# The normalisation of attention's result, with its sums, powers and scaling placed later among the first layer's blocks

**Profile.** The page is one execution under the profiler, slowest core; times in us unless marked ns, Lnnn a source line. Parts: engine busy times, 40 slices in busy tenths (PEclk is TensorE's granted clock), DMA queues, the critical chain, the costliest instruction groups (busy, mean ns, idle before and its releaser), DMA issues. The chain is left out here.

```text
span 2105.9 us, 41895 instructions
## 1 busy us (share of the span) xinstructions
PE 1911.5 (91%) x11812; PEld 1137.0 (54%) x11812; DVE 1450.1 (69%) x3424; ACT 1062.6 (50%) x2554; POOL 706.4 (34%) x753
## 2 busy tenths in 40 slices
PE   6878999999999999999999888898899997999954
PEld 3543434434444434434434366676788876888843
DVE  6778888988988988888988343344377663333354
ACT  2324667667667666666666533343333321344433
POOL 5752441111112322322322125665300056233333
PEclk8876999999999999999999998999999999999987
DMA  3433442221222321322222113333211024222376
GB/s 107 136 113 106 118 123 54 67 63 28 67 65 59 87 77 45 88 76 73 87 67 55 48 48 108 110 96 108 86 61 61 11 100 151 73 91 89 105 260 208
DMA packets 205012, 188.39 MB, mean 89 GB/s; under 512 B 92360, under 2 KB 184824, under 8 KB 204408
## 3 DMA queue, kind: packets, MB, share of 16 engines
q1 hardware_dynamic: 185864, 137.95, 22.8%
q0 software_dynamic: 15888, 46.16, 6.3%
q10 hardware_dynamic: 3168, 3.15, 0.5%
HBM read 117.97 MB, written 86.51 MB: 97 GB/s over the span
## 5 line engine op out<-in xcount | busy, mean ns | idle before, releaser
L1635 DVE TENSOR_REDUCE mx<-ps 128x1 f32<-128x512 f32 (+3 forms) x1536 | 762.7, 549 | 90.1 <-PE ps L843 70.8
L1277 ACT ACTIVATE fbuf<-ps 128x512 f32<-128x512 f32 (+3 forms) x1024 | 460.3, 508 | 241.3 <-PE ps L854 233.4
L839 PE MATMUL ps<-rbuf 72*128 72x512 bf16 (+3 forms) x1536 | 504.5, 336 | 27.9 <-DVE mx L1635 14.9
L854 PE MATMUL ps<-rbuf 75*128 75x512 bf16 (+3 forms) x1536 | 500.9, 333 | 20.5 <-DMA rbuf<-mrows 19.2
L854 PEld LDWEIGHTS ps<-rbuf 75*128 75x128 bf16 x1536 | 149.8, 98 | 331.4 <-ACT fbuf L1277 142.4
L1277 ACT ACTIVATE gbuf<-ps 128x512 f32<-128x512 f32 (+2 forms) x512 | 211.0, 471 | 90.5 <-PE ps L854 79.4
L700 POOL DMA_INDIRECT y_scr<-wstage,bidx x138 | 138.2, 1001 | 294.3 <-ACT wstage L1343 270.5
L693 POOL TENSOR_SCALAR_AFFINE_SELECT gbuf<-gbuf 128x512 f32<-128x512 f32 x96 | 62.2, 648 | 515.6 <-ACT gbuf L1277 515.5
L839 PEld LDWEIGHTS ps<-rbuf 72*128 72x128 bf16 x1536 | 151.2, 98 | 154.9 <-DVE mx L1635 126.5
L869 PE MATMUL ps<-fbuf 128*32 128x512 f32 (+3 forms) x2048 | 229.8, 521 | 2.3 <-issue 0.2
L843 PE MATMUL ps<-maskq,identb 128*128 128x128 bf16 x1024 | 229.1, 224 | 0.0
(11 more groups left out here) (224 smaller groups left out, 3014.1 us busy)
## 6 DMA issues: line engine op xcount, KB each, us to landing
xs_scr<-in_pad SPq DMA_DIRECT2D x16, 1360.0 KB, 6.3
gbuf<-xs_scr SPq DMA_DIRECT2D x138, 136.0 KB, 2.1
rbuf<-q_scr SPq DMA_DIRECT2D x192, 96.0 KB
gbuf<-y_scr SPq DMA_DIRECT2D x16, 1024.0 KB, 6.1
rbuf<-k_scr SPq DMA_DIRECT2D x192, 48.0 KB
q_scr<-gbuf SPq DMA_DIRECT2D x48, 128.0 KB
a_scr<-fbuf SPq DMA_DIRECT2D x64, 64.0 KB, 2.2
gbuf<-a_scr SPq DMA_DIRECT2D x8, 512.0 KB, 4.7
```

Source lines behind the costliest of these rows:

```text
L839: ins = pe.matmul(o, qst[par][0:PROWS, i // 4, m, P * (i % 4):P * (i % 4 + 1)], kst[par][0:PROWS, m % 2, 512 * piece:512 * piece + width], ...
L854: pe.matmul(o, kst[par][0:SROWS, m % 2, P * j:P * (j + 1)], qst[par][0:SROWS, h, m, t0:C], start=True, stop=True).then_inc(b_scores, 1)
L1277: act.activation(prob(s)[:, t0:C], ps[:, s % SRING, t0:C], ACT.Exp, scale=SCALE).then_inc(b_exp, 1)
L1635: dve.tensor_reduce(mx[:, i // 4, piece, n:n + 1], ps[:, SRING + s % SRING, 0:width], AX, ALU.max, negate=True).then_inc(b_maxed, 1)
```

**Starting point.**

- median of 3 runs: 2109.15 us (2099.99 to 2110.27)
- the profiled execution: 2107.66 us, its span 2105.9 us
- TensorE busy, share of the span: 1911.5 us, 91%
- VectorE: 1450.1 us, 69%
- ScalarE: 1062.6 us, 50%
- GpSimd: 706.4 us, 34%
- granted TensorE clock, mean: 0.947 of full speed
- first layer's block phase: from about 1235 to 1504 us of the span
- second layer's block phase: from about 1788 to 2005 us

**Task.**

```
xn = _layernorm(x)                                    # 4096 rows of 256
# attention: 16 heads, each the difference of two causal softmaxes
attn = attn1 - lambda_full * attn2                    # (4, 1024, 16, 16)
rms = jnp.sqrt(jnp.mean(attn * attn, axis=-1, keepdims=True) + EPS)
attn = attn / rms * rms_w * (1.0 - LAMBDA_INIT)
s = attn.reshape(B, T, 256) @ Wo
# mixture of experts, two layers, six experts, two of them for each row
for j in range(2):
    h  = xf @ Wup[e];  h = silu(h @ Wg[e]) * h;  eo = h @ Wdown[e]
    y  = residual + weighted eo + shared expert;  xf = rmsnorm(y) * norm_w[j]
out = x + s * _silu(xf)
```

**Modification.** The same steps of the normalisation are placed at other blocks, and no instruction is added or removed. VectorE's clamp and ScalarE's square stay at block 8c+2. The sums move from 8c+3 to 8c+5, the four power pieces from the scatters of 8c+2 to 8c+5 to those of 8c+6 to 8c+9, the scaling from 8c+7 to 8c+12, which is block 4 of the next group, and the store from 8c+9 to 8c+16. There it stands right behind the norm load of group c+2; the last group's store stands behind the loop.

```diff
+NORM_AT, POWER_AT = (2, 5, 12), 6
@@ SyncE
-                if q % 8 == 1 and q > 8:
-                    store_norm(q // 8 - 1)
+                if q % 8 == 0 and q >= 16:
+                    store_norm(q // 8 - 2)
+            store_norm(NCH - 1)
@@ GpSimd
                 send_out(0, q)
-                c, piece = q // 8, q % 8 - 2
-                if c < NCH and 0 <= piece < 4:
+                c, piece = divmod(q - POWER_AT, 8)
+                if 0 <= c < NCH and piece < 4:
                     norm_power(c, piece)
@@ VectorE
                     rows_index(j, q)
-                    if j == 0 and q // 8 < NCH and q % 8 in (2, 3, 7):
-                        norm(q // 8, (2, 3, 7).index(q % 8))
+                    for part in range(3):
+                        c, at = divmod(q - NORM_AT[part], 8)
+                        if j == 0 and at == 0 and 0 <= c < NCH:
+                            norm(c, part)
```

**After the run.** Run time went down by 1.4%.

The changed kernel takes 2079.07 us, the median of 4 executions (2074.05 to 2083.45), beside 2109.71 us before (4 executions, 2099.99 to 2116.03): a ratio of 0.986, 95% interval 0.981 to 0.990, some 30 us. Measured again, with five executions of it and eleven of the kernel before, it was 2081.47 against 2108.80, ratio 0.986 (0.983 to 0.989). The forecast was 2072, with a range from 2059 to 2091.

What follows compares the result with a forecast made beforehand. The prediction took VectorE's wait for GpSimd's powers, with the clock's fall, as the first block phase's 50.4 us excess over TensorE's floor. Less 12.8 us of remaining stalls, 37.6 us are gained: 2072 us, range 2059 to 2091.

Steps and rivals of the forecast that it cites:

- The bound: First layer's block phase: 50.4 us above TensorE's floor, 31.7 of it stalls from the powers' wait, 18.7 mainly the clock.
- The wait that stays: Scaling in seven groups: still starts 2.99 us after the index before it, leaving 1.70 us of TensorE stall each.
- The clock at zero: TensorE behind the remaining 1.70 us stalls: no fall of the clock, 0 us taken, bounds 0 and 11.6.
- Rival (a): TensorE's clock falls at every remaining stall: 11.6 us more, 2084 us; chance 0.22.
- The rows behind load and store: SyncE's queue, block 8c+4: rows behind norm load and store come 1.85 us late, six times; bounds 0 and 4.55.
- That the two stalls don't add: Powers' wait and late rows hit the same blocks; a group pays only the larger: 12.8 us in all.
- The sum at no cost: VectorE's sum, one block behind the previous group's scaling: costs nothing; without cover, under 1 us a group.
- The eighth group hidden behind the last block: Last group's scaling: its wait is covered because VectorE's next work needs other stages first; otherwise 1.7 us once.
- SyncE's wait: SyncE at the store's new place: the forecast has no term for it waiting on a late scaling.
- rival (d): SyncE's queue becomes the phase's bound: at rows 8 us late, 13.5 us slower, 2124 us; chance 0.03.
- The total: Whole kernel: 37.6 us gained, 2071.6 or 2072 us against the median of the runs shown.

Runs made afterwards that it cites:

- The run with both edits: The changed kernel with sums at 8c+6, scaling at 8c+13 and stores at 8c+15: phase 214.1 us, total 2060.9 us (single execution).
- the kernel with the last group early: The changed kernel with the eighth group's sums behind block 60 and its powers from 60, scaling as it was: 2077.66 us against 2081.47.

**Why the prediction was right, and where it was off.**

**The bound** (powers' wait as the cause of the phase's excess, clock included): right. With the powers replaced the phase is 209.8 us, 49.1 less, and 50.5 us of the total are gone (one execution of each); the prediction had 50.4 above its floor. Its stalls of 31.7 us are 31.6 by the intervals. The remaining 18.7 it called "mainly the clock": the blocks behind the stalls lose 16.0. The floor itself, 208.5, is known only to some microseconds, as the same phase takes 206.2 to 211.7 in the other profiles.

**The wait that stays** (2.99 us after the index, 1.70 of stall): right for the first group to the hundredth, 3.00 and 1.70. It rests on the chain of 15.55 us in the earlier trace rows repeating: in the kernel after the first power starts at 1273.31 and L1788 at 1288.84, 15.53 us later.

**The clock at zero:** right. The phase's clock is 0.99 and the matmul behind the first stall, with TensorE idle for 1.46 us before it, takes 0.47 us. The stalls that are left in the kernel after are mostly shorter than the 1.7 us that was argued about, but with the store at 15 there are five of 1.63 to 1.68, and behind four of them the next interval is 3.26 to 3.34 us (the fifth runs into number 32). Rival (a) fell, with its 2084 only 3 to 5 us from the medians, so the total alone would not have told them apart.

**The rows behind load and store** (1.85 us late, bounds 0 and 4.55): the mechanism was right and sits at the six places named; the size was 0.92 to 1.56, median 1.28. The term that was too large is the adding of three stretches of DMA work: 7.5 us after the load's issue were forecast, 6.7 measured at the first.

**That the two stalls don't add:** right in the main. Their sum in the kernel after is 4.9 + 7.8 = 12.7 us, against 12.8 forecast; that is partly luck, as the late rows cost less and left 0.4 to 0.8 us of the powers' stall in most groups. The store at 8c+15 shows the exchange, 7.8 to 2.7 one way and 3.5 to 8.1 the other. The run with both edits does not confirm it: its gain is about the sum of the single gains.

**The sum at no cost:** off. The step "L1743 is then ready about half a microsecond before TensorE wants it" failed behind a stall: 0.25 to 0.49 us a time, 2.3 in all; the prediction's bound for it, under 1 us a group, holds. The phase is 3.0 us longer than the 221.3 that the sum implied (208.5 + 12.8). These 2.3 us and 1.9 at number 32 would make 4.2; the two forecast stalls are 0.1 less than forecast, and the small losses elsewhere are 1.1 less than in the second layer's phase that served as floor.

**The eighth group hidden behind the last block:** wrong. The step took as cover that VectorE's next work needs TensorE's and ScalarE's first. That cover was there, 2.6 us by the kernel with the last group early, nearly enough for the first group's wait of 2.71. What failed is that the wait was taken to be the same as in the other groups. It is 5.42: with no further block to prepare, VectorE makes the last index 0.56 us after the one before (1469.97 and 1470.53) and not 3.03, so it comes to the scaling 2.5 us earlier. That costs 2.8 us once; "if that cover were missing it would cost 1.7 us once" was too little too. Moving that group's powers earlier gave the 2.8 back in the passage.

**SyncE's wait:** no cost was forecast for SyncE waiting on a late scaling, rightly for the place 8c+16. At 8c+13 the same store has it, 3.8 us at the longest. That is the mechanism closest to rival (d), and even there the phase was 230.0 us, against 258.9 before. (The 2124 of rival (d) should read 2123, by 2109.15 and its own 13.5.)

**The total:** 2.8 in the passage and 3.0 in the phase are 5.8 us, and 2072 with them is 2077.8, beside medians of 2079.1 and 2081.5. The rest, 1 to 4 us, is within what the medians vary by; so is most of the 5.8, so that the account of it rests on the intervals, not on the totals.

**What to carry to other kernels.**

When a wait is split by moving both its producer and its consumer, count the distance between them, not how far each went: here four and five blocks of moving bought one, and moving the consumer alone by two, with the store behind it, left no wait. Then follow every instruction that was queued with them, the transfers above all: a store behind a load, both ahead of a small load that is due, made it late by about as much as the stall that was left. And look at the last group by itself; where the loop runs out, the blocks that hid its work are no longer there.

**What the hardware showed that was not expected.**

One power of 128x16 elements on GpSimd takes 2.93 us, and a multiplication in the same form of instruction 0.23, a factor of 13. Nearly the whole excess of 50 us in the first layer's phase came from waiting for these powers, and went both with the multiplication (209.8 us) and with the powers as they are and the scaling two blocks later (209.9). And the 512 KB store takes 5.4 us to land right behind a 512 KB load, where the earlier trace rows have 3.4 for it. The three transfers together take 6.7 us, less than the 10.2 of their times one by one (4.7, 3.4 and 2.1), yet long enough to make 136 KB late.
